# A 3x3 convolution on TensorE: from 27 split fp32r matmuls a half image to plain fp32 with stacked row taps, and attention's first work moved earlier

## The edit

The convolution is computed in plain fp32 without the split into parts. The 64x64 weights of a tap are stored for each image (`WC`), and per image there is a plane with its channels on its own 64 partitions and, shifted up by one row by a DMA between SBUF halves, on the other 64. A matmul of 128 rows and 64 columns so covers row taps 0 and 1 (`rows01`); row tap 2 is covered by four matmuls of 64x64, one for each image and half image (`rows2`). A pair has nine slots: three of `rows01` for half 0, three of `rows2` for both halves, three of `rows01` for half 1. ScalarE writes both planes of a pair, GpSimd clears their edges only. The pointwise part of a pair comes inside the next pair, at slot 3. The statistics for attention's group norm are taken in pair 3, attention's operands follow in pair 4, and the 32 score tiles are put into pairs 5, 6 and 7.

```diff
-        WS = sb("WS", [P, 2, 9, P], F32R)
+        WS = sb("WS", [P, 2, L], F32R)
+        WC = sb("WC", [P, 9, C])
...
-        LBP = TMP[:, 4 * L:4 * L + 9 * P]
-        def padded(n):
-            return R[:, n * PW * PW:(n + 1) * PW * PW].rearrange("p (a c) -> p a c", a=PW)
-        UH, UL = [padded(0), padded(1)], [padded(2), padded(3)]
-        UF = [TMP[:, b * L:(b + 1) * L] for b in range(2)]
+        PLANES = RB[:, 0:4 * PW * PW].rearrange("p (n a c) -> p n a c", n=4, a=PW)
+        UA, UB = [PLANES[:, b] for b in range(2)], [PLANES[:, 2 + b] for b in range(2)]
+        OF_A, OF_B = slice(0, C), slice(C, P)
...
-        PER = 27
-        FILLS = {(6, 0): (4, 19), (6, 1): (9, 0), (7, 0): (9, 0), (7, 1): (10, 0)}
+        SLOTS1 = 9
+        FILLS = {5: (3, 7), 6: (0, 12), 7: (0, 13)}
+        def fills_at(p, slot):
+            first, count = FILLS[p]
+            start = sum(c for q, (_, c) in FILLS.items() if q < p)
+            return [start + j for j in range(count) if first + j * (SLOTS1 - first) // count == slot]
...
+            def shifts(p):
+                b = p % 2
+                rows = slice(PW, PW * PW)
+                to = slice(0, (PW - 1) * PW)
+                for u, done, src, dst in ((UA, "ua_done", OF_A, OF_B), (UB, "ub_done", OF_B, OF_A)):
+                    flat = u[b].rearrange("p a c -> p (a c)")
+                    if done == "ub_done" and p == 0:
+                        sp.wait_ge(s["ub_first"], 1)
+                    else:
+                        sp.wait_ge(s[done], p + 1 if done == "ua_done" else p)
+                    sp.dma_start(flat[dst, to], flat[src, rows])                        .then_inc(s["shifted_odd" if b else "shifted_even"], 16)
...
+            sp.wait_ge(s["edges_done"], 3)
+            for p in range(6):
+                shifts(p)
+            stacked(0, 0)
+            shifts(6)
+            shifts(7)
+            stacked(1, 1)
+            stacked(2, 2)
...
-            def low(p, b):
-                if isinstance(p, int) and p == 0:
-                    v.wait_ge(s["u_ready"], 1)
-                v.wait_ge(s["uh_done"], p + 1)
-                need(v, s["conv_mm"], 2 * p - 2)
-                v.tensor_tensor(inner(UL[b]), UF[b].rearrange("p (y x) -> p y x", y=HH), inner(UH[b]),
-                                ALU.subtract).then_inc(s["ul_done"], 1)
...
+            v.wait_ge(s["edges_done"], 3)
+            v.tensor_scalar(inner(UB[0])[OF_B], X[OF_B, 0, :].rearrange("p (y x) -> p y x", y=HH),
+                            SB[OF_B, 0:1], TB[OF_B, 0:1], ALU.mult, ALU.add).then_inc(s["ub_first"], 1)
+            for p in range(4):
+                if p:
+                    i = add1(p - 1, (p - 1) % 2)
+                if p == 3:
+                    link(i)
+                    coefs_stat(0, 3)
+                relu(p, p % 2, 0)
+                if p == 3:
+                    coefs_var(GN2A, 0, 3)
+                relu(p, p % 2, 1)
+            coefs_shift(GN2A, 0, 3)
+            add1(3, 1)
             for h in range(2):
                 operands(0, h)
-            relu(5, 1, 1)
-            add1(4, 0)
-            low(7, 1)
+            relu(4, 0, 0)
+            relu(4, 0, 1)
             for c in range(2):
                 biased(0, c)
                 negative(0, 0, c)
                 positive(0, 0, c)
-            for h in range(2):
-                operands(1, h)
             at = 0
-            for (p, h), (count, _) in FILLS.items():
-                for n in range(at, at + count):
-                    maximum(0, *divmod(n, 2))
-                    if n == 17:
-                        both_parts(0, 0)
-                at += count
-                if h == 1 and p == 7:
-                    both_parts(0, 1)
-                relu(p, p % 2, h)
-                if h == 1 and p == 6:
-                    add1(5, 1)
-            add1(6, 0)
+            for p in (5, 6, 7):
+                for k in range(SLOTS1):
+                    if k == 3:
+                        add1(p - 1, (p - 1) % 2)
+                    if k == 6:
+                        relu(p, p % 2, 0)
+                    if (p, k) == (6, 5):
+                        operands(1, 0)
+                    if (p, k) == (6, 6):
+                        operands(1, 1)
+                    for n in fills_at(p, k):
+                        maximum(0, *divmod(n, 2))
+                        if n == 17:
+                            both_parts(0, 0)
+                        if n == 31:
+                            both_parts(0, 1)
+                relu(p, p % 2, 1)
             link(add1(7, 1))
...
-            def high(p, b):
-                a.wait_ge(s["u_ready"], p + 1)
+            def natural(p, u, of, done):
                 need(a, s["conv_mm"], 2 * p - 2)
-                act(inner(UH[b]), UF[b].rearrange("p (y x) -> p y x", y=HH), ACT.Copy)\
-                    .then_inc(s["uh_done"], 1)
-            a.wait_ge(s["zero_done"], 1)
+                act(inner(u[p % 2])[of], X[of, p, :].rearrange("p (y x) -> p y x", y=HH), ACT.Identity,
+                    scale=SB[of, p:p + 1], bias=TB[of, p:p + 1]).then_inc(s[done], 1)
+            a.wait_ge(s["edges_done"], 3)
             a.wait_ge(s["coef_ready"], BN1 + 1)
-            act(inner(UH[0]), X[:, 0, :].rearrange("p (y x) -> p y x", y=HH), ACT.Identity,
-                scale=SB[:, 0:1], bias=TB[:, 0:1]).then_inc(s["uh_done"], 1)
-            high(1, 1)
-            with a.Fori(1, 3) as k:
-                high(2 * k, 0)
-                high(2 * k + 1, 1)
+            natural(0, UA, OF_A, "ua_done")
+            for p in range(1, 6):
+                natural(p, UA, OF_A, "ua_done")
+                natural(p, UB, OF_B, "ub_done")
...
-            g.memset(R[:, 0:4 * PW * PW].bitcast(F32), 0.0).then_inc(s["zero_done"], 1)
...
-            g.wait_ge(s["lbp_in"], 16)
-            link(g.tensor_copy(WS[:, 0, :, :].rearrange("p a b -> p (a b)"), LBP))
-            link(g.tensor_tensor(WS[:, 1, :, :].rearrange("p a b -> p (a b)"), LBP,
-                                 WS[:, 0, :, :].rearrange("p a b -> p (a b)"), ALU.subtract))
...
+            g.wait_ge(s["sums_done"], 10)
+            for edge in (PLANES[:, :, 0, :], PLANES[:, :, PW - 1, :], PLANES[:, :, 1:PW - 1, 0:PW:PW - 1]):
+                g.memset(edge, 0.0).then_inc(s["edges_done"], 1)
...
-            for p in range(7):
-                u1(p)
+            for p in range(5):
...
-            def conv(p, b, h, extra={}):
-                if h == 0:
-                    t.wait_ge(s["uh_done"], p + 1)
-                need(t, s["y1_done"], 2 * p + h - 1)
-                rows = HH // 2
-                for n in range(PER):
-                    w, u = ((0, UH), (1, UH), (0, UL))[n // 9]
-                    if h == 0 and n == 18:
-                        t.wait_ge(s["ul_done"], p + 1)
-                    y, xx = divmod(n % 9, 3)
-                    for step in extra.get(n, ()):
+            BAND = HH // 2
+            def conv_out(of, h):
+                return PS[of, h, :].rearrange("p (y x) -> p y x", y=BAND)
+            def rows01(p, h, dx):
+                b = p % 2
+                y = slice(h * BAND, (h + 1) * BAND)
+                mm(conv_out(OF_A, h), WC[:, dx, :], UA[b][:, y, dx:dx + WW], start=(h == 0 and dx == 0),
+                   stop=(h == 1 and dx == 2))
+                return mm(conv_out(OF_B, h), WC[:, 3 + dx, :], UB[b][:, y, dx:dx + WW],
+                          start=(h == 0 and dx == 0), stop=(h == 1 and dx == 2))
+            def rows2(p, dx):
+                b = p % 2
+                for of, u in ((OF_A, UA), (OF_B, UB)):
+                    for h in range(2):
+                        k = (OF_A, OF_B)[h]
+                        y = h * BAND + 2 - (k is not of)
+                        i = mm(conv_out(of, h), WC[k, 6 + dx, :], u[b][k, y:y + BAND, dx:dx + WW],
+                               start=(h == 1 and dx == 0), stop=(h == 0 and dx == 2))
+                return i
+            def pointwise(p, b, h):
+                t.wait_ge(s["y1_done"], 2 * p + h + 1)
+                need(t, s["x1_done"], 2 * p + h - 1)
+                mm(bank(4 + h), mat("w11"), YF[b][:, h * HALF:(h + 1) * HALF]).then_inc(s["w1_mm"], 1)
+            def turn1(p, extra={}):
+                t.wait_ge(s["shifted_odd" if p % 2 else "shifted_even"], 32 * (p // 2) + 32)
+                for k in range(SLOTS1):
+                    if k == 3 and p:
+                        pointwise(p - 1, (p - 1) % 2, 0)
+                        pointwise(p - 1, (p - 1) % 2, 1)
+                    for step in extra.get(k, ()):
                         step()
-                    i = mm(bank(h).rearrange("p (y x) -> p y x", y=rows), WS[:, w, n % 9, :],
-                           u[b][:, h * rows + y:h * rows + y + rows, xx:xx + WW], start=(n == 0), stop=(n == PER - 1))
-                i.then_inc(s["conv_mm"], 1)
-            def pointwise(p, b, h, ahead=True):
```

(76 more changed lines are left out.)

## The program it belongs to

```python
# block 1 (x is the group-normalized input)
xn = (x - mean) * rsqrt(var + 1e-5) * gamma + beta          # batch norm
y = conv3x3(xn, w_lbp, padding=1)                           # 64 -> 64 channels, weights -1, 0, 1
y = relu(y) + x
out = einsum("bchw,oc->bohw", y, w_1x1) + b_1x1

# block 2, start (x is the group-normalized input)
e1, e2 = prelu(w1 @ x + b1), prelu(w2 @ x + b2)             # 32 x 1024 each
score = softmax(e1.T @ e2, axis=2)
```

## Where the time went without the edit

| | before |
|---|---|
| median of 3 runs | 795.33 us |
| the profiled execution's own time | 792.69 us |
| its span in the profile | 790.9 us |
| mean granted TensorE clock | 0.953 |
| TensorE busy | 677.0 us (86%) |
| VectorE busy | 567.0 us (72%) |
| ScalarE busy | 417.5 us (53%) |
| GpSimd busy | 422.4 us (53%) |

### One profiled run, no edit

The page is one execution under the profiler, slowest core; times in us unless marked ns, Lnnn a source line. Parts: engine busy times, 40 slices in busy tenths (PEclk is TensorE's granted clock), DMA queues, the critical chain, the costliest instruction groups (busy, mean ns, idle before and its releaser), DMA issues.

```text
span 790.9 us, 9151 instructions
## 1 busy us (share of the span) xinstructions
PE 677.0 (86%) x2570; PEld 348.3 (44%) x2570; DVE 567.0 (72%) x893; ACT 417.5 (53%) x719; POOL 422.4 (53%) x260
## 2 busy tenths in 40 slices
PE   4776888885399998997989999998999999957777
PEld 2332323231277775663434344343434343227773
DVE  7996899997423435786967777686868688885546
ACT  2486889894300003106356575746475656785570
POOL 5446787874421223102968869594959598110500
PEclk9897999998599999998999999999999999988899
DMA  8000000000000003012303030301203030000005
GB/s 308 0 0 1 1 0 0 0 0 1 0 1 0 0 1 80 1 40 50 71 1 81 1 81 1 72 11 25 56 0 80 0 80 0 1 1 1 0 2 212
DMA packets 8105, 24.90 MB, mean 31 GB/s; under 512 B 2048, under 2 KB 2176, under 8 KB 7936
## 3 DMA queue, kind: packets, MB, share of 16 engines
q1 hardware_dynamic: 8064, 24.45, 11.3%
HBM read 6.09 MB, written 4.19 MB: 13 GB/s over the span
## 4 chain that ended last, share of the span: by engine, by line
PE 56%; DVE 20%; issue 9%; ACT 7%; POOL 5%; DMA 1%; SPq 1%; ACTq 0%; DVEq 0%; POOLq 0%
PE PS L1437 13%; PE PS L1514 12%; PE PS L1503 8%; PE PS L1481 7%; DVE RB L403 3%; PE PS L1462 2%; PE PS L1472 2%; DVE SM L626 2%; DVE RB L765 2%; PE PS L1532 2%; DVE RB L478 1%; DVE PS L470 1%; PE PS L1444 1%; PE PS L1679 1%; DVE RB L485 1%
## 5 line engine op out<-in xcount | busy, mean ns | idle before, releaser
L626 DVE TENSOR_REDUCE SM<-PS 128x1 f32<-128x512 f32 x256 | 165.5, 685 | 75.5 <-PE PS L1481 71.7
L1008 ACT ACTIVATE RB<-PS 128x512 f32<-128x512 f32 x256 | 139.2, 599 | 96.8 <-PE PS L1503 95.7
L1244 POOL TENSOR_TENSOR RB<-RB 128x1024 f32<-128x1024 f32 x60 | 140.9, 2367 | 3.0 <-DVE RB L655 1.2
L1437 PE MATMUL PS<-R,WS 128*128 128x512 f32 x432 | 119.9, 424 | 4.1 <-ACT R L972 4.1
L1503 PE MATMUL PS<-R 98*128 98x512 f32 x256 | 100.3, 468 | 11.8 <-ACT R L1014 7.5
L1437 PEld LDWEIGHTS PS<-R,WS 128*128 128x128 f32 x432 | 83.5, 194 | 30.8 <-issue 9.0
L1481 PE MATMUL PS<-R 96*128 96x512 f32 x256 | 88.5, 410 | 9.0 <-DVE SM L626 5.3
L1514 PE MATMUL PS<-RB 128*64 128x512 f32 x320 | 85.4, 616 | 0.0
L1503 PEld LDWEIGHTS PS<-R 98*128 98x128 f32 x256 | 41.0, 190 | 92.6 <-ACT RB L1008 66.3
L1376 PE MATMUL PS<-RA,W 128*128 (+1 forms) x128 | 62.5, 631 | 9.6 <-DVE RB L478 6.2
L1234 POOL TENSOR_TENSOR WS<-RA,WS 128x512 fp32r<-128x512 f32 x14 | 26.4, 1902 | 67.6 <-ACT WS L992 47.4
(11 more groups left out here) (179 smaller groups left out, 1193.2 us busy)
## 6 DMA issues: line engine op xcount, KB each, us to landing
R<-WS SPq DMA_DIRECT2D x84, 128.0 KB, 2.4
X<-x SPq DMA_DIRECT2D x8, 512.0 KB, 7.7
out<-X SPq DMA_DIRECT2D x7, 512.0 KB, 2.6
R<-R SPq DMA_DIRECT2D x24, 128.0 KB, 2.4
W<-pack SPq DMA_DIRECT2D x1, 1072.0 KB, 12.0
RB<-pack SPq DMA_DIRECT2D x1, 576.0 KB, 12.8
out<-X SPq DMA_DIRECT2D x2, 256.0 KB, 2.4
W<-pack SPq DMA_DIRECT2D x1, 201.0 KB, 3.5
```

What stands on the lines that cost most here:

```text
L626: v.tensor_reduce(MX[:, par, tile, h:h + 1], bank(2 + h), AX.X, ALU.max)\
L1008: act(slot[:, h * HALF:(h + 1) * HALF], bank(4 + h), ACT.Exp).then_inc(s["p_ready"], 1)
L1244: i = g.tensor_tensor(out, out, PT[j % SLOTS][par], ALU.add)
L1437: i = mm(bank(h).rearrange("p (y x) -> p y x", y=rows), WS[:, w, n % 9, :], u[b][:, h * rows + y:h * rows + y + rows, xx:xx + WW], start=( ...
```

## Measured

The kernel now needs 4.4% less time.

| | before | after |
|---|---|---|
| median | 795.09 us (794.18 to 796.64, 4 runs) | 760.69 us (756.01 to 762.54, 4 runs) |
| ratio, 95% interval | | 0.9557 (0.951 to 0.9603) |
| the profiled execution's own time | 792.69 us | 759.97 us |
| its span | 790.9 us | 758.2 us |
| TensorE busy | 677.0 us | 642.8 us |

A forecast was written before the change was run, and what follows sets the result against it. The prediction took TensorE to bound the convolution stage: about 30 us saved in matmul slots, less 4 for the first plane and 7 of stalls, leaves 19 us, giving 776 us, range 767 to 790.

The forecast's parts named there:

- TensorE bounds the stage: From first convolution matmul to attention's first scores, TensorE is the limit: busy 137.6 of 143.3 us, VectorE 73.3.
- A pair's nine slots cost 9.4 us: Convolution per image pair: six slots of 128x64 halves at 1.01 us, three of 64x64 pieces at 1.1.
- A saving of 3.7 us a pair: Convolution: 13.1 us of matmuls per image pair falls to 9.4, about 30 us over eight pairs.
- The pieces run side by side across row halves too: Row tap 2 in the convolution: four 64x64 pieces share a slot, estimated at 1.1 us.
- the forecast's way to a slower kernel: 64x64 pieces don't overlap across row halves: 2.02 us a slot, 22 us added, near 800 us; chance of slower 0.09.
- 4 us lost at the start, copy and shifts of the first plane: Convolution start: the first pair waits for a copy and two shifts through DMA, some 4 us.
- 7 us of extra stalls, from VectorE's maxima, two score banks and the score stack's moves: Pairs 5 to 7 interleave imperfectly, and coefficients, stack and DMAs sit on a shorter stage: 7 us.

## Review

### Why the time fell further than predicted

The main cause of the gain is TensorE time in the convolution: it was the limit of that stage before and after, and its busy time there fell from 137.6 to 103.9 us, while the stage fell from 143.3 to 108.3. Matmuls of 128x64, and of 64x64, run side by side. A slot of two 128x64 fp32 matmuls takes 0.855 us and covers two row taps of both images; one full-array matmul with block-diagonal weights takes the same and covers one. With row tap 2 as 128x64 matmuls padded with zeros instead of 64x64 pieces, the kernel took 776.4 us instead of 760.7. With plain fp32 on full 128x128 weights, no stacked taps, it took 802.8 in its one run, more than the 794.6 of the kernel before beside it. So plain fp32 in itself gained nothing. That kernel drops the shifted planes and the half-width matmuls together, so their shares are not told apart.

- **TensorE bounds the stage: right.** It is busy for 103.9 of 108.4 us after the change, and 19.5 us more of matmul time made the kernel 15.7 us slower.
- **A pair's nine slots cost 9.4 us: wrong, and this is the step that failed.** The forecast took 1.01 us for two 128x64 fp32 matmuls from attention, where such a pair stands alone between full-array matmuls, and 1.1 for four 64x64 pieces. In a row they take 0.855 and 0.91, and a pair of images 7.9 us: the 1.01 held the cost of a change between narrow and full-array matmuls, which a row of halves does not pay in each slot. A saving of 3.7 us a pair was forecast, 5.2 was had; over eight pairs that is 12 of the 15 us by which the forecast was short. The trace before had the right number: five pairs of halves in a row, 20 records, take 4.51 us, 0.87 each without the tail of 0.17, at the end of attention (below).
- **The pieces run side by side across row halves too: right**, 0.91 us for four; the forecast's way to a slower kernel, in which they do not and a slot costs 2.02 us, did not come about.
- **4 us lost at the start, copy and shifts of the first plane: right.** The first convolution matmul came at 217.2 us instead of 213.0. TensorE waited 8.8 us for it, on the shift's DMA, instead of 4.1 before; in the kernel without stacked taps and shifts it waited 4.1 again.
- **7 us of extra stalls, from VectorE's maxima, two score banks and the score stack's moves: wrong in kind, and that the size fits is luck.** TensorE's idle time in the stage did not grow (5.7 to 4.5 us). What it lost instead is busy time, a cost that the forecast did not have: 42 us were saved in the slots, but busy time fell by 33.7. Each group of score tiles that stands between narrower matmuls costs 0.35 us more for the change to the full array and back. There are 24 such groups; four stand beside other full-array work, and the other 20 make an estimated 7 us. With the tiles in 16 groups busy time fell from 103.9 to 101.7. The pointwise matmuls pay it too: from one pair's to the next pair's (rows below) it is 9.95 us, where nine slots and four records at 0.43 are 9.6, some 2.5 us over seven pairs. Together that is 9.5 us against the 8.3 that are missing, no exact account, as smaller groups of full-array matmuls and the clock are not in it. In the kernel with full-array matmuls throughout, which has no such changes, TensorE was busy for 50.2 us more, and not for the 60 that its slots alone would add (8 pairs at 15.4 instead of 7.9 us): 10 us, which agrees.
- **Not seen: attention's first pass.** Before, the planes lay in the tensor of the score stacks, so the DMAs that fill the second stack waited for the last convolution matmul. The change put the planes elsewhere and dropped that wait. From first scores to first products attention took 14.1 us before and 10.0 after. The forecast had nothing for it. Putting the wait back alone cost 7.8 us, more than the 4.1 between the two kernels: the moves start 3.0 us ahead of the first scores instead of 5.3, as less pointwise work is left to cover them.
- **The new placement of attention's first work** was in the forecast only as a source of stalls. With that work placed as before, and the new convolution kept, the kernel took 762.7 us, 2.0 more than the changed one and not told apart from it by the intervals. So it carries at most a small part of the gain.

The row of the kernel before that had the cost of narrow matmuls in a row, and its first convolution matmuls:

```profile
213.00 28.45 PE L1437 MATMUL PS<-R,WS 128*128 128x512 f32 x108 [4.08 <-ACT R L972]
...
690.84 4.51 PE L1514 MATMUL PS<-RB 128*64 128x512 f32 x20
```

The pointwise matmuls of two pairs in a row, kernel after:

```profile
229.34 1.98 PE L1465 MATMUL PS<-RB,W 128*128 128x512 f32 x4
...
239.29 1.99 PE L1465 MATMUL PS<-RB,W 128*128 128x512 f32 x4
```

The 2.2 us more after the last scores are not explained. The other kernels, with the same code there, took 100.2 to 102.5 us for that part, so it need not be the change.

### What to carry to other kernels

In a stage bound by TensorE, count slots of the whole array: two halves or four quarters that write different PSUM partitions or banks shared a slot here, and a contraction over only 64 rows can be filled up by a shifted copy of the same data on the other partitions. Take the cost of such matmuls from rows where they follow each other, and price changes to full-array matmuls apart (0.35 us for one and back here); group the full ones. When a change moves a buffer, look for waits elsewhere that only that buffer's place made necessary.

### What was not expected of the hardware

- A matmul over the full width between narrower ones costs more than its columns: 0.43 us instead of 0.24 for a 96x128 score tile of 512 columns, and 1.02 instead of the 0.86 that a further slot adds for a slot of 64x64 pieces behind it; 0.35 us for one round trip, to the full array and back. Putting two tiles side by side pays it once for both (0.66 us). The Trainium skill says, in "TensorEngine Tiling (Array Packing)", Key Properties, that changing the tiling mode drains TensorE; these rows agree, with 0.35 us for the two changes of a round trip.
- Four fp32 matmuls of 64x64 with 512 columns, eight records, cost what two of 128x64 cost: each further slot of them adds 0.86 us (8 records 1.02, 16 1.88, 24 2.74), where a slot of two halves takes 0.855.
- An idle stretch costs more than itself. In the kernel with the wait put back TensorE waited 5.55 us at attention's start. The granted clock fell during the wait and was 0.50, the level of 1.2 GHz, from 330 us to 342 us, though matmuls ran again from 332.2; the same matmuls then kept TensorE busy for 11.8 us instead of 8.8. In the changed kernel, without that wait, the clock stayed at 1.00.
